# Gated delta-rule heads of a decoder: another order of work within a head, q one head further ahead, and a second q buffer

**Profiler page.** How to read it: one execution, slowest core, us unless ns; L and a number is a source line. 1 busy time by engine, 2 the same in 40 slices (tenths; PEclk the granted TensorE clock), 3 DMA queues, 4 the chain that set the end, 5 groups by cost and what they waited for, 6 DMA issues and landing times. The chain is left out here.

```text
span 1824.2 us, 26903 instructions
## 1 busy us (share of the span) xinstructions
PE 1555.6 (85%) x10344; PEld 1139.2 (62%) x10344; DVE 1106.1 (61%) x1950; ACT 669.1 (37%) x1252; POOL 445.9 (24%) x724
## 2 busy tenths in 40 slices
PE   4895899999999999999999999548999476666887
PEld 3453677777777777777777788435555365354543
DVE  2696465766677657666776565432333643867884
ACT  1352454445444543454445444012111221525440
POOL 0082450812605408127045000000000111002220
PEclk9898889888988998899889988878999766787999
DMA  1443314023113131141131210160000000000000
GB/s 34 131 139 114 78 56 105 7 81 87 56 34 78 56 98 14 63 104 48 42 79 56 63 23 7 59 248 0 0 1 0 12 8 1 1 1 1 0 1 23
DMA packets 107338, 91.65 MB, mean 50 GB/s; under 512 B 86024, under 2 KB 92560, under 8 KB 104144
## 3 DMA queue, kind: packets, MB, share of 16 engines
q1 hardware_dynamic: 107216, 89.99, 16.6%
HBM read 69.50 MB, written 20.47 MB: 49 GB/s over the span
## 5 line engine op out<-in xcount | busy, mean ns | idle before, releaser
L1593 PE MATMUL ps<-xT,wf 128*128 128x512 f32 x640 | 303.9, 607 | 30.0 <-DVE hd_qT L1142 14.0
L1593 PEld LDWEIGHTS ps<-xT,wf 128*128 128x128 f32 x640 | 114.9, 194 | 146.7 <-issue 102.7
L1956 DVE SCALAR_TENSOR_TENSOR hd_bp<-ps,w,hd_E 128x512 f32<-128x512 f32 (+1 forms) x256 | 137.4, 610 | 50.6 <-issue 26.0
L1523 POOL TENSOR_SCALAR_AFFINE_SELECT hd_cbc<-hd_cbc 128x256 f32<-128x256 f32 x64 | 26.0, 406 | 519.3 <-DMA hd_kT<-kT_d 479.2
L1142 DVE SCALAR_TENSOR_TENSOR hd_vT<-ps,wf,hd_vT 128x510 f32<-128x510 f32 (+2 forms) x192 | 140.1, 743 | 8.3 <-ACT hd_vT L1843 3.8
L1240 POOL TENSOR_TENSOR h_inv_inv<-h_inv_inv,h_inv_prod 128x31 f32<-128x31 f32 (+15 forms) x217 | 121.3, 559 | 17.0
L1674 PE MATMUL ps<-hd_wo,hd_gT 128*128 128x256 f32 x512 | 123.0, 384 | 2.3 <-DVE x L2027 2.3
L272 PE MATMUL ps<-xT,gate 128*128 128x512 f32 x256 | 114.0, 599 | 6.2 <-PEq L161 6.2
L2020 DVE SCALAR_TENSOR_TENSOR hd_gT<-ps,hd_nwh,hd_sz 128x512 f32<-128x512 f32 x64 | 48.0, 750 | 112.6 <-PE ps L1664 112.6
L1237 POOL TENSOR_TENSOR h_inv_prod<-h_inv_low,h_inv_inv 128x31 f32<-128x31 f32 (+15 forms) x217 | 109.8, 506 | 17.5
L1674 PEld LDWEIGHTS ps<-hd_wo,hd_gT 128*128 128x128 f32 x512 | 95.6, 192 | 27.2 <-issue 13.4
(11 more groups left out here) (287 smaller groups left out, 3439.5 us busy)
## 6 DMA issues: line engine op xcount, KB each, us to landing
hd_cbc<-crow_d SPq DMA_DIRECT2D x16, 1024.0 KB, 6.0
wf<-in_wf SPq DMA_DIRECT2D x16, 646.0 KB, 4.0
kT_d<-ks_kc SPq DMA_DIRECT2D x16, 512.0 KB, 3.1
hd_kT<-kT_d SPq DMA_DIRECT2D x16, 512.0 KB, 7.9
hd_Z<-invT_d SPq DMA_DIRECT2D x64, 64.0 KB, 4.5
hd_wo<-in_wo SPq DMA_DIRECT2D x16, 256.0 KB, 4.0
gate<-in_gate SPq DMA_DIRECT2D x1, 4096.0 KB, 15.3
h_inv_gram<-gram_d SPq DMA_DIRECT2D x28, 128.0 KB, 7.1
```

What stands on the lines that cost most here:

```text
L1593: last = nc.tensor.matmul(k.ps[:, g, :], wf[e][:, at:at + P], k.xT[:, c, g * BANK:(g + 1) * BANK], start=c == 0, stop=c == KT - 1)
L1956: last = nc.vector.scalar_tensor_tensor(out=out[:, b, v], in0=k.ps[:, bank + c, 0:2 * n].rearrange("p (n t) -> p n t", n=2), scalar=col(k. ...
```

**Timings so far.**

| what | value |
|---|---|
| time, median of 3 runs | 1825.93 us (1824.42 to 1828.4) |
| the profiled execution's own time, and its span | 1825.95 us, 1824.2 us |
| busy over the whole span: PE, DVE, ACT, POOL | 85%, 61%, 37%, 24% |
| first and last record of the outputs' matmul (L1783), 16 heads | 232.3 us, 1146.5 us |
| PE, one half of a projection (2 matmuls, x4 records, L1593) | a next one every 1.72 us |
| PE, one project_outputs (L1674, x8 records) | 1.72 us to the next instruction |
| PE, one grams (L1636, L1637), one turn_v or turn (L1655, L1664) | 1.31 us, 0.44 us |
| PE, attention outputs of one sequence (L1783 to L1785) | 1.34 us |

**Computes.**

```python
qkv = jnp.einsum('btc,dc->btd', x, W_qkv)
z = jnp.einsum('btc,dc->btd', x, W_z)
...
xp = jnp.pad(qkv, ((0, 0), (KC - 1, 0), (0, 0)))
qkv_c = sum((xp[:, j:j + Tq, :] * conv_w[:, j] for j in range(KC)))   # KC = 4
q = _l2norm(qkv_c[..., :QD].reshape(Bq, Tq, NK, DK))
k = _l2norm(qkv_c[..., QD:2 * QD].reshape(Bq, Tq, NK, DK))
v = qkv_c[..., 2 * QD:].reshape(Bq, Tq, NK, P, DV)
...
def step(S, inp):
    q_t, k_t, v_t, b_t, d_t = inp
    Sk = jnp.einsum('bhi,bhipj->bhpj', k_t, S)
    dv = b_t[..., None] * (v_t - Sk)
    upd = jnp.einsum('bhi,bhpj->bhipj', k_t, dv)
    S = S * d_t[:, :, None, :, None] + upd
    o = jnp.einsum('bhi,bhipj->bhpj', q_t, S)
    return (S, o)
...
rms = jax.lax.rsqrt(jnp.mean(out * out, axis=-1, keepdims=True) + EPS_RMS)
out = out * rms * norm_w
out = out.reshape(Bq, Tq, VD) * jax.nn.silu(z)
y = jnp.einsum('btd,cd->btc', out, W_out)
```

**Patch.** No operation is added or dropped. q has two buffers, and q of head h+2 (not h+1) is projected and convolved in head h, after the second solve; in banks 0 and 1 the turn is now v0, v1, q of the head after, z0, z1. The parts of head h-1's outputs stand between the steps of the inversion. The attention outputs of sequences 0 and 1 come ahead of z0, those of 2 and 3 between z0 and z1. On VectorE the normalisation of head h's outputs stands at the end of head h, ahead of the second z gate and of head h+1's weigh; before, it stood in head h+1 behind its four weighs. The level-2 products move from banks 6 and 7 to banks 2 and 3, the solutions from 2 and 3 to 4 and 5.

```diff
-        wo, cbc, kT, qT = two("wo", [P, PV, C]), ..., sb("qT", [P, TOK])
+        wo, cbc, kT, qT = two("wo", [P, PV, C]), ..., two("qT", [P, TOK])
...
             def project_q(m, e, h, halves=range(2), first=False):
...
-                        pe.wait_ge(sz_ready, 4 * h - 2 + g + 1)
+                        pe.wait_ge(v_conv, 4 * (h - 1) + 2 + g + 1)
...
             def project_v(v, e, h, halves=range(2)):
-                    if v == 0:
-                        pe.wait_ge(q_conv, G * h + g + 1)
+                    if v == 0 and is_first(h):
+                        pe.wait_ge(q_conv, g + 1)
+                    elif v == 0:
+                        pe.wait_ge(sz_ready, 4 * h - 2 + g + 1)
...
             def project_z(v, e, h, halves=range(2)):
-                    if v == 0:
+                    if v == 0 and h < NK - 1:
+                        pe.wait_ge(q_conv, G * (h + 1) + g + 1)
+                    elif v == 0:
...
# TensorE, the new body (before: lines 1684 to 1802)
+                turn_v(h, 0)
+                turn_v(h, 1)
+                grams(m, e, h, 0)
+                grams(m, e, h, 1)
+                turn_v(h, 2)
+                turn_v(h, 3)
+                grams(m, e, h, 2)
+                grams(m, e, h, 3)
                 if prev:
+                    turn_outputs(h - 1, 0, (r_ready, B * h + 3))
+                pe.wait_ge(zm_loaded[e], 16 * (2 * GB - 1) * (m + 1))
+                level1_right(m, e, h, every[:-2 * PV])
+                if prev:
+                    project_outputs(*before, 0, (r_ready, B * h + 4))
+                level1_right(m, e, h, every[-2 * PV:], True)
+                if prev:
+                    turn_outputs(h - 1, 1)
                 if nxt:
+                    project_v(0, e1, h1, (0,))
+                level1_left(e, h, 0)
+                if prev:
+                    project_outputs(*before, 1)
+                level1_left(e, h, 2)
+                if prev:
+                    turn_outputs(h - 1, 2)
+                if nxt:
+                    project_v(0, e1, h1, (1,))
+                level2_right(e, h)
                 if prev:
                     project_outputs(*before, 2)
+                    turn_outputs(h - 1, 3)
+                level2_left(e, h)
                 if nxt:
+                    project_v(1, e1, h1, (0,))
+                solve_first(e, h)
+                if nxt:
+                    project_v(1, e1, h1, (1,))
+                carry(h)
                 if prev:
                     project_outputs(*before, 3)
+                solve_second(e, h)
+                if m < LAST:
+                    project_q(m + 1, e, h + 2)
                 if nxt:
                     if prev:
                         pe.wait_ge(gT_ready, B * h)
                     norms_q(e1, h1)
+                attend(h, (0, 1))
+                if nxt:
+                    project_z(0, e1, h1)
+                attend(h, (2, 3))
+                if nxt:
+                    project_z(1, e1, h1)
...
# ScalarE, the end of the new body
+                copy_u(h, 1, u1_ready, u1_out)
+                if m < LAST:
+                    last_tap_q(m + 1, e, h + 2)
                 if nxt:
                     decay(e1, h1, 0)
+                copy_o(h, prev, (0, 1))
                 if nxt:
                     tanh_z(0, h1)
+                copy_o(h, prev, (2, 3))
                 square_o(h)
                 if nxt:
                     tanh_z(1, h1)
+                    for b in range(1, B):
+                        decay(e1, h1, b)
...
# VectorE, the new body behind the four weighs
+                if prev:
+                    gate_outputs(1 - e, h - 1, 0)
...
-                    normalise(1 - e, h - 1)
+                    add_outputs(h - 1, 0)
+                    gate_outputs(1 - e, h - 1, 1)
...
+                    convolve_v(0, e1, h1, (0,))
...
+                    add_outputs(h - 1, 1)
+                    gate_outputs(1 - e, h - 1, 2)
...
+                    convolve_v(0, e1, h1, (1,))
...
+                    add_outputs(h - 1, 2)
+                    gate_outputs(1 - e, h - 1, 3)
...
+                    convolve_v(1, e1, h1, (0,))
+                subtract_carry(h)
...
+                    convolve_v(1, e1, h1, (1,))
...
+                    add_outputs(h - 1, 3)
...
+                if m < LAST:
+                    convolve_q(e, h + 2)
                 if nxt:
+                    keep_q(e1, h1)
                     gate(0, e1, h1)
+                normalise(e, h)
                 if nxt:
                     gate(1, e1, h1)
```

More of the change, by code:

```diff
@@ L1458, in heads @@
         wf, wf_loaded = k.wf, k.wf_loaded
-        wo, cbc, kT, qT = two("wo", [P, PV, C]), two("cbc", [P, PV, B, T]), two("kT", [P, TOK]), sb("qT", [P, TOK])
+        wo, cbc, kT, qT = two("wo", [P, PV, C]), two("cbc", [P, PV, B, T]), two("kT", [P, TOK]), two("qT", [P, TOK])
         vT, th, sz = sb("vT", [P, PV, TOK]), two("th", [P, BANK]), two("sz", [P, PV, TOK])
@@ L1634, in grams @@
                 first, seq, second = slice(b * T, b * T + P), slice(b * T, (b + 1) * T), slice(b * T + P, (b + 1) * T)
-                for n, src in enumerate((kT[e], qT)):
+                for n, src in enumerate((kT[e], qT[e])):
                     nc.tensor.matmul(k.ps[:, bank, n * T:(n + 1) * T], kT[e][:, first], src[:, seq], start=True, stop=True)
@@ L1682, in project_outputs @@
                 output(e, m, h, q, bank_free or (added, B * h + q))
[L1684 to L1708, removed]
-                        u = unit(b, c, v)
[L1710 to L1723, removed]
@@ new lines, in _, with level1_right @@
+            chunk = lambda b, c, v: (bp0[:, b, v, 0, 0:P], bp1[:, b, v, 0, :])[c]
+            every = [(b, c, v) for b in range(B) for c in range(2) for v in range(PV)]
+            HALF = 2 * BLK
+            def level1_right(m, e, h, some, last_of_head=False):
+                pe.wait_ge(bp_ready, B * h + some[-1][0] + 1)
+                pe.sem_inc(passed, 1)
+                for g in (0, 2):
+                    at, to = slice(g * BLK, (g + 1) * BLK), slice((g + 1) * BLK, (g + 2) * BLK)
+                    for b, c, v in some:
+                        u = unit(b, c, v)
+                        last = nc.tensor.matmul(k.ps[to, 2, u * BLK:(u + 1) * BLK], chunk(b, c, v)[at, to], M[e][at, u, 0:BLK], start=True, stop=True)
+                if last_of_head:
+                    last.then_inc(t1_ready, 1)
@@ new lines, in level1_left @@
+            def level1_left(e, h, g):
+                pe.wait_ge(t1_out, 2 * h + g // 2 + 1)
+                pe.sem_inc(passed, 1)
+                at, to = slice(g * BLK, (g + 1) * BLK), slice((g + 1) * BLK, (g + 2) * BLK)
+                for b, c, v in every:
+                    u = unit(b, c, v)
+                    last = nc.tensor.matmul(k.ps[at, 3, u * BLK:(u + 1) * BLK], t1[to, u, :], Z[e][to, u, to], start=True, stop=True)
+                    if g == 0:
+                        last = nc.tensor.matmul(k.ps[to, 3, u * BLK:(u + 1) * BLK], Z[e][to, u, to], t1[to, u, :], start=True, stop=True)
+                last.then_inc(l1_ready, 1)
@@ L1734, in body, with level2_left @@
                     last.then_inc(t2_ready, 1)
[L1735 removed]
+            def level2_left(e, h):
                 pe.wait_ge(l1_out, 3 * (h + 1))
@@ L1741, in body, with solve_first @@
                         u = a * TILES + i
-                        last = nc.tensor.matmul(k.ps[0:HALF, 6 + a, i * HALF:(i + 1) * HALF], t2[HALF:P, u, :], Z[e][HALF:P, u, HALF:P], start=True, stop=True)
+                        last = nc.tensor.matmul(k.ps[0:HALF, 2 + a, i * HALF:(i + 1) * HALF], t2[HALF:P, u, :], Z[e][HALF:P, u, HALF:P], start=True, stop=True)
                     last.then_inc(l2_ready, 1)
+            def solve_first(e, h):
+                pe.wait_ge(r_ready, B * (h + 1))
                 for v in range(PV):
@@ L1747, in body, with carry @@
                         at = ((b % 2) * PV + v) * P
-                        last = nc.tensor.matmul(k.ps[:, 2 + b // 2, at:at + P], Z[e][:, unit(b, 0, v), :], R[:, b, 0, v, :], start=True, stop=True)
+                        last = nc.tensor.matmul(k.ps[:, 4 + b // 2, at:at + P], Z[e][:, unit(b, 0, v), :], R[:, b, 0, v, :], start=True, stop=True)
                         if v == PV - 1 and b % 2:
                             last.then_inc(u0_ready, 1)
[L1751 to L1754, removed]
+            def carry(h):
                 for a in range(2):
@@ L1759, in body, with solve_second @@
                             at = ((b % 2) * PV + v) * P
-                            last = nc.tensor.matmul(k.ps[:, 4 + a, at:at + P], bp0[:, b, v, 0, P:T], U[:, b, 0, v, :], start=True, stop=True)
+                            last = nc.tensor.matmul(k.ps[:, 2 + a, at:at + P], bp0[:, b, v, 0, P:T], U[:, b, 0, v, :], start=True, stop=True)
                     last.then_inc(x1_ready, 1)
[L1762 to L1766, removed]
+            def solve_second(e, h):
```

(112 more changed lines are left out.)

54 lines of the change are left out of this document (13 added, 41 removed).

**Effect.** Slower: a run takes 2.9% more time than it did.

The changed kernel took 1877.61 us (median of 4, 1875.41 to 1885.21) against 1825.92 us: ratio 1.0293, 95% interval 1.0267 to 1.0318. The profiled execution has a span of 1883.5 us (1824.2 before); its own time is the longest of the four.

The account below looks back on a forecast made before the run. TensorE sets the pace mid-head, about 60 us a head; 3.2 us removed but some 8.6 us idle at each turn gives 64.6. Fifteen turns cost 70 us, somewhat more if the clock drops: 1900 us, between 1860 and 1930.

Parts of the forecast that it names:

- The term of 3.2 us won per head: TensorE mid-head: projections and output parts fill 1.4 us of idle time and about 1.8 us hidden in the first solve.
- 43.7 us of work behind the gap: TensorE work after the turn's idle stretch, forecast to follow without a wait, giving about 64.6 us a head.
- The term of 4.6 us lost in each of 15 turns: Turn of a head: about 64.6 us instead of 60.0, so 15 x 4.6 = 70 us over fifteen turns.
- The clock drops in the new gaps: TensorE's new idle gaps at the turns: a lower clock there would cost somewhat more than the 70 us.
- The strongest way to the other side: Normalisation overlaps more than reckoned, TensorE's later work absorbs the delay; only the removed 3 us a head count: about 1785 us.

**Why the prediction was right, and where it was off.**

The main cause of the measured 51.7 us: the change put VectorE's normalisation of a head's outputs ahead of the second z gate and of the next head's weighs, and TensorE has too little work between the attention outputs and the first result that needs the weighs. With the normalisation back behind the weighs and the output parts that need it one slot later, but q's lookahead, its second buffer, the new banks and the split attention outputs kept, the kernel took 1828.6 instead of 1877.6 us (1.0004 of the time before). In a turn into an odd head, from the second solve of one head to that of the next, TensorE idled 0.8 us before, 7.6 in the changed kernel and 3.4 to 3.8 with the normalisation put back.

- **The direction and the mechanism held.** Forecast: slower, 1900 us, because a chain of copy, square, normalisation, second gate, weighs and output gate takes 20.9 us from the last attention output to the first output projection, and TensorE has 12.3 us of work in it. In the trace of the changed kernel that stretch is 22.55 us in a turn into an odd head (636.28 to 658.83), and TensorE loses 10.1 us in it instead of the forecast 8.6. Of the 1.65 us that the chain is longer, 1.1 are the normalisation, 8.4 us from its reduction to its last scaling instead of 7.2. The second z gate stood ahead of the weighs before as well; what is new is that it, and they, come behind the normalisation. Taking 2 us of small operations out of the chain made the kernel 24 us faster; taking 2 us of ScalarE's wait out of the same turn changed nothing (1882.8 us), since VectorE still came last.

- **The term of 3.2 us won per head was too small, and half of its reason was wrong.** The forecast took 1.4 us of idle time from a stretch of 60 us and 1.8 from the first solve, which took 3.77 us where the second takes 1.95, I said because the first waits for the inverse's last copy. It didn't wait: the granted clock was 0.50 there, and from 632.4 to 642.6 us altogether. In the new order, with projections between the steps of the inversion, it was 1.00, and the level-2 products and the first solve took 5.8 instead of 10.2 us: 4.4 us won by the clock alone. The two errors, 1.5 us more lost and 1.2 more won, nearly cancelled, and so did a slip in the sum (43.7 us of work behind the gap, where 60.0 less 3.2 and 12.3 leaves 44.5): that a turn into an odd head took 64.8 us, next to the forecast 64.6, is in part luck. The kernel before with 3.4 us of idle matmuls per head in that place had the full clock and turns into odd heads 0.7 us shorter. The Trainium skill, "TensorE: Matmul & The Clock Gate", section "What's actually happening", knows two states, 1.2 and 2.4 GHz, and calls the throttled one the default that activity releases. The trace agrees on the two levels: stretches at 0.50 or 0.51 and at 1.00; the 0.60 around the grams behind the new gap is the mean of a stretch with both.

- **The term of 4.6 us lost in each of 15 turns was one average for two kinds of turns.** I took 60 us as a head's time from one stretch. The kernel before had 59.1 us into odd heads and 63.75 into even ones, in which VectorE also prepares blocks for the next pair of heads. After the change both take 64 to 66: 5.7 us lost in the first kind, about 1.5 in the second, 34.0 and 10.8 us of the 53.4 us between the first and the last second solve. In the second kind TensorE already idled 4.1 us a turn before the change and 6.1 after it. Over 15 turns the kernel before took 60.7 us a turn, not 60.0, and the changed one 64.3, not 64.6: that makes some 15 of the 22 us by which 1900 was too high. Most of the rest is what the forecast added for the clock.

- **"The clock drops in the new gaps" held**, with a price of its own: behind the gap two grams took 4.34 us instead of 2.62. Two us taken out of the chain gave nothing in turns into odd heads, since there the first output projection then ran at half clock (3.65 us, where it took 1.97 in the changed kernel).

- **The strongest way to the other side** (the normalisation overlaps, about 1785 us) didn't happen with this order. With the normalisation behind the weighs and ScalarE's decays moved ahead of the attention outputs' copies the kernel took 1805.3 us, 0.985 of the time before, so the new order does hold a gain.

- **What keeps the mended orders above their own forecasts is in good part the clock.** With the normalisation put back (forecast 1812, measured 1828.6 us) turns into odd heads take 58.5 us in the first half and up to 65.75 in the second, with the same idle time; the granted clock was 1.00 in the first and 0.87 in the second. With ScalarE's decays moved too (forecast 1770, measured 1805.3 us) turns into odd heads of 56.7 us at 1.00 and one of 62.7 at 0.89 have the same 1.8 us idle, and five turns into even heads ran at 0.89.

Open: why the clock falls behind the gap of one head and not behind that of another with the same waits.

**What to carry to other kernels.**

On an engine that isn't the bottleneck the order still decides: before work is moved ahead of something, add up what then stands in one row between the bottleneck's last output and the next result it needs, and compare it with the work that the bottleneck has left. A wait that is taken away counts only if no other ends later: the same edit of ScalarE's order was worth nothing while VectorE came last, and 23 us once it didn't. Look at the granted clock of a stretch before you call a long matmul a wait, and of every turn of a loop before you compare two orders, and measure more than one period of a loop: here every second head had another limit.

**What the runs showed of the hardware that I had not expected.**

TensorE's clock fell to half in a stretch where the page counts it as fully busy: 3.20 of 3.20, 3.40 of 3.40 and 3.60 of 3.60 us at 0.50 or 0.51, behind small products and a short wait. Four added 128x512 matmuls per head kept it at 1.00. Work that nobody needs paid for itself in the heads in which nothing else was late. Large matmuls alone are no guarantee: in the slow turns of the kernel with the normalisation put back half a projection (128x512) ran at half clock too, 3.78 instead of 1.98 us, and the clock stayed at 0.50 for some 12 us of full busy time.

Tiny VectorE operations can take ten times their time while GpSimd works. In the kernel before, the combination of the floor with the mean squares (128x8) took 0.16 us in an odd head and 1.83 us in an even one, in which GpSimd inverts blocks; with the normalisation put back, a 128x16 operation took 2.26 instead of 0.17 us; it started 0.07 us behind a GpSimd operation of 2.30 us (594.81 us) and ended 0.03 us behind it. The Trainium skill, "SBUF — State Buffer", section "Who interferes with whom", says that the two engines share a pair of ports as a lock, which a VectorE operation with two SBUF inputs contends for with a GpSimd operation that reads SBUF, as do some VectorE operations of one input in their two-port modes. The durations fit; no run here took GpSimd's work away.
